# The first sequence's norm is spread over the partitions by TensorE, weights are rounded by ScalarE, and the engines' orders are new

### What is the reference?

```python
def mx_quant(x):                      # blocks of 32 along the contraction axis
    amax = max(abs(block))
    scale = exp2(floor(log2(amax)) - 6)
    return clip(round(block / scale), -128, 127) * scale

x = x + rwkv(layernorm(x), Wr, Wk, Wv, Wg, Wo, ...)    # 32 heads of 16
x = x + attention(layernorm(x), ctx, ctx)              # 32 query heads on 8 key heads
h = bf16(layernorm(bf16(layernorm(x))) * ln_w + ln_b)
h = bf16(mx_quant(h) @ mx_quant(W1) + b1)
x = x + bf16(a + bf16(mx_quant(gelu(h)) @ mx_quant(W2) + b2))   # a = bf16(layernorm(x))
```

### What does the change do?

TensorE spreads sequence 0's norm: it multiplies the norm's column, broadcast as the stationary operand, with the identity, and ScalarE copies the result out of PSUM. Later sequences keep the way through DRAM, and their counts of the semaphore go down by one. The rounding of the weights (adding a large constant and taking it away again) is now two ScalarE passes, and the bound at 127/32 moved to VectorE's last pass. All engines' lists, and SyncE's list of transfers, are in another order; the diff shows the start of ScalarE's and GpSimd's.

```diff
         def norms_to_all(e, n):
-            e.wait_ge(sem("row_norm"), 16 * (n + 1))
+            e.wait_ge(sem("row_norm"), 16 * n)
...
         def _(e):                                      # TensorE
+            def first_norms():
+                e.wait_ge(sem("act_rs_q"), 3)
+                for k in range(2):
+                    done = e.matmul(bank_a[:, k * T:(k + 1) * T], norm_q[:, k:k + 1].to_broadcast([P, P]), ident[:, :],
+                                    start=True, stop=True)
+                done.then_inc(sem("pe_norms"), 1)
...
+            first_norms()
             centre_values()
+            project("k", 0, bank_b, "dve")
             project("r", 0, bank_a, "pool")
-            project("k", 0, bank_b, "dve")
...
             def w12_quantise(n):                       # VectorE
                 key, w = f"w{n % 2}", wst[n % 2]
-                e.wait_ge(sem("pool_w_scale"), n + 1)
-                e.tensor_scalar(w, w, TOP, MAGIC32, ALU.min, ALU.add).then_inc(sem("dve_w_round"), 1)
-                e.wait_ge(sem("dve_w_round"), n + 1)
+                e.wait_ge(sem("act_w_round"), 2 * n + 2)
...
-                e.scalar_tensor_tensor(blocks(wq[n % 2]), blocks(w), MAGIC32, per_block(pow2[key], 32),
-                                       ALU.subtract, ALU.mult).then_inc(sem("dve_w_q"), 1)
+                e.scalar_tensor_tensor(blocks(wq[n % 2]), blocks(w), TOP, per_block(pow2[key], 32),
+                                       ALU.min, ALU.mult).then_inc(sem("dve_w_q"), 1)
...
+            def first_norms_copied():                  # ScalarE
+                e.wait_ge(sem("pe_norms"), 1)
+                e.activation(norms[:, :, :].rearrange("p t k -> p k t"), bank_a[:, 0:2 * T].rearrange("p (k t) -> p k t", k=2),
+                             ACT.Copy).then_inc(sem("norms"), 16)
...
+            def w12_rounded(n):
+                w = wst[n % 2]
+                e.wait_ge(sem("pool_w_scale"), n + 1)
+                for i in range(2):
+                    if i:
+                        e.wait_ge(sem("act_w_round"), 2 * n + 1)
+                    e.activation(w, w, ACT.Identity, bias=magic[:, i:i + 1]).then_inc(sem("act_w_round"), 1)
...
             rstd_exp("q", 0)
-            norms_out(e, 0)
+            first_norms_copied()
             rates()
-            norms_to_all(e, 0)
+            w12_rounded(0)
+            w12_rounded(1)
             decays(0)
             decays(1)
+            w12_rounded(2)
+            w12_rounded(3)
             centred()
             later_loads()
...
             for n in range(11, 27):                    # ScalarE, two table loads fewer in each round
...
                 queries_x(n - 3)
+                gate_in(n - 2)
                 e.preload_act_table_set(TABLE_GELU)
+                gate_tanh(n - 2)
                 gelu(n - 5, 3)
-                gate_tanh(n - 2)
+                gelu(n - 5, 2)
                 e.preload_act_table_set(TABLE_EXP)
                 rstd_log("q", n)
-                gate_in(n - 2)
-                e.preload_act_table_set(TABLE_GELU)
-                gelu(n - 5, 2)
-                e.preload_act_table_set(TABLE_EXP)
...
             bonuses(0)                                 # GpSimd
-            normalise_q(0)
             w12_scaled(0)
             w12_scaled(1)
             bonuses(1)
             w12_scaled(2)
             w12_scaled(3)
-            mixed(0, "g")
+            normalise_q(0)
             mixed(0, "r")
             w12_scaled(4)
+            mixed(0, "g")
```

More of the change, by code:

```diff
@@ L320, in _ @@
             load("Wg", wt["Wg"][:, :, :], weights["Wg"])
+            load_w12(2)
             w12_turned(0)
-            load_w12(2)
             load_w12(3)
             w12_turned(1)
+            w12_turned(2)
             load_w12(4)
+            load_w12(5)
+            load_turned(1)
+            norms_out(e, 1)
             next_x(2)
-            w12_turned(2)
+            norms_to_all(e, 1)
             w12_turned(3)
-            norms_out(e, 1)
-            load_ctx(0)
-            load_turned(1)
@@ L332, in _ @@
-            load_w12(5)
-            norms_to_all(e, 1)
             load_w12(6)
             w12_turned(4)
+            load_turned(2)
             earlier_values(0)
-            w12_turned(5)
[L338 to L343, removed]
+            w12_turned(6)
+            load_w12(8)
+            load_w12(7)
+            norms_out(e, 2)
+            load_ctx(0)
+            earlier_values(1)
@@ L344, in _ @@
+            norms_to_all(e, 2)
+            w12_turned(5)
             load_w12(9)
+            load_w12(10)
             next_x(3)
-            w12_turned(6)
-            load_w12(10)
+            queries_spread(0)
+            w12_turned(8)
             w12_turned(7)
-            w12_turned(8)
-            load_ctx(1)
[L351 to L356, removed]
+            load_turned(3)
@@ L357, in _ @@
+            load_w12(11)
+            maxima_to_rows(0)
+            load_w12(12)
+            w12_turned(9)
+            w12_turned(10)
+            earlier_values(2)
+            load_ctx(1)
+            norms_out(e, 3)
             load_w12(13)
-            norms_out(e, 3)
             norms_to_all(e, 3)
+            even_sums(0)
+            next_x(4)
+            load_w12(14)
             w12_turned(11)
[L361 to L364, removed]
@@ L434, in _ @@
             next_x(9)
+            load_ctx(6)
+            even_sums(5)
             gelu_turned(3, 1)
+            odd_outputs(5)
             earlier_values(7)
-            odd_outputs(5)
+            queries_spread(6)
             store(3)
-            load_ctx(7)
-            queries_spread(6)
             load_turned(9)
@@ L490, in _ @@
             norms_to_all(e, 27)
+            load_ctx(25)
+            even_sums(24)
+            gelu_turned(22, 1)
+            odd_outputs(24)
             earlier_values(26)
-            gelu_turned(22, 1)
             next_x(28)
-            odd_outputs(24)
-            load_ctx(26)
             queries_spread(25)
             store(22)
-            load_turned(28)
             maxima_to_rows(25)
             hidden_turned(24)
+            norms_out(e, 28)
+            load_turned(28)
+            gelu_turned(23, 0)
+            load_ctx(26)
+            norms_to_all(e, 28)
             even_sums(25)
-            norms_out(e, 28)
-            gelu_turned(23, 0)
-            norms_to_all(e, 28)
             next_x(29)
+            gelu_turned(23, 1)
+            odd_outputs(25)
             earlier_values(27)
-            gelu_turned(23, 1)
-            load_turned(29)
-            odd_outputs(25)
             queries_spread(26)
-            load_ctx(27)
             store(23)
             maxima_to_rows(26)
+            load_turned(29)
+            norms_out(e, 29)
             hidden_turned(25)
+            gelu_turned(24, 0)
+            load_ctx(27)
             even_sums(26)
-            gelu_turned(24, 0)
-            norms_out(e, 29)
+            earlier_values(28)
             norms_to_all(e, 29)
@@ L780, in _ @@
             scores_max(0, 0)
+            e.wait_ge(sem("dve_x1"), 1)
+            values_r(1, 0)
+            e.wait_ge(sem("dve_mx0"), 1)
+            scores_r(1, 1)
+            e.wait_ge(sem("act_expv"), 1)
+            turn_maxima(0)
             e.wait_ge(sem("dve_vz"), 2)
             project("r", 2, bank_a, "pool")
[L783 to L788, removed]
+            values_r(1, 1)
+            e.wait_ge(sem("dve_Ra1"), 2)
+            scores_x(0, 0)
+            e.wait_ge(sem("act_neg"), 1)
+            head_variance(1)
             e.wait_ge(sem("act_rT"), 3)
             project_v(2)
-            values_r(1, 1)
-            e.wait_ge(sem("act_neg"), 1)
-            head_variance(1)
             e.wait_ge(sem("act_gt"), 2)
@@ L814, in _ @@
             scores_max(1, 1)
+            e.wait_ge(sem("act_kT"), 3)
+            project("g", 2, bank_b, "pool")
+            e.wait_ge(sem("act_oT1"), 1)
+            turn_sums(0)
             e.wait_ge(sem("dve_x1"), 2)
             values_r(2, 0)
-            e.wait_ge(sem("act_oT1"), 1)
-            turn_sums(0)
+            e.wait_ge(sem("dve_mx1"), 2)
+            scores_max(1, 0)
             e.wait_ge(sem("dve_rd"), 1)
             turn_out(0)
-            e.wait_ge(sem("dve_mx1"), 2)
-            scores_max(1, 0)
+            e.wait_ge(sem("dve_vz"), 3)
+            project("r", 3, bank_a, "pool")
+            e.wait_ge(sem("dve_nm"), 1)
+            turn_maxima(1)
+            e.wait_ge(sem("dve_mx0"), 2)
+            scores_r(2, 1)
             e.wait_ge(sem("act_gt"), 3)
@@ L876, in _ @@
             project("r", 4, bank_a, "pool")
+            values_r(3, 1)
+            e.wait_ge(sem("dve_Ra1"), 4)
+            scores_x(2, 0)
             e.wait_ge(sem("act_gt"), 4)
@@ L896, in _ @@
             project_out(3)
+            e.wait_ge(sem("dve_ze1"), 2)
+            up(1, 3, bank_b)
             e.wait_ge(sem("act_oT0"), 3)
```

(122 more changed lines are left out.)

648 lines of the change are left out of this document (306 added, 342 removed).

### Where does the old version spend its time?

One profiled execution on the slowest core, in us unless ns is written; L12 is line 12 of the kernel. 1 busy time (PEld: TensorE's weight loads), 2 busy tenths in 40 slices (PEclk: granted clock), 3 DMA queues, 4 the chain that ended last, 5 costly groups with the idle time before them and its releaser, 6 DMA issues.

```text
span 1401.9 us, 37590 instructions
## 1 busy us (share of the span) xinstructions
PE 1240.5 (88%) x14760; PEld 775.3 (55%) x14760; DVE 1175.5 (84%) x1960; ACT 822.5 (59%) x1547; POOL 712.3 (51%) x764
## 2 busy tenths in 40 slices
PE   2486889999999999999999999999999999999854
PEld 2364556556666655566666665556656655556411
DVE  4889788888888888888888888898888888999875
ACT  1133546656666666676666666667666656666641
POOL 3666545544555555455555455455555555454322
PEclk8698999999999999999999999999999999999977
DMA  6845523232234333422233333322323332222122
GB/s 213 209 88 116 121 64 79 59 83 56 54 69 79 80 79 79 63 57 73 62 75 76 76 80 79 79 64 56 72 61 72 76 80 60 73 63 64 48 53 49
DMA packets 151167, 109.90 MB, mean 78 GB/s; under 512 B 113744, under 2 KB 119888, under 8 KB 150224
## 3 DMA queue, kind: packets, MB, share of 16 engines
q1 hardware_dynamic: 149840, 104.22, 33.0%
q10 hardware_dynamic: 1152, 3.28, 0.7%
HBM read 49.75 MB, written 8.42 MB: 41 GB/s over the span
## 4 chain that ended last, share of the span: by engine, by line
PE 44%; DVE 19%; DMA 19%; issue 7%; POOL 7%; SPq 2%; ACT 1%; POOLq 0%; DVEq 0%; ACTq 0%
PE bank_b L620 12%; DMA norms<-row_norm 7%; PE bank_a L620 6%; DMA row_norm<-norm_q 6%; PE bank_a L610 6%; DVE xx L1651 3%; PE bank_y L674 3%; PE rt L639 2%; PE rt L691 2%; PE rt L706 2%; POOL xT L3405 2%; POOL xT L3403 2%; PE bank_o L712 2%; DVE mix_k L1658 2%; DMA gmem<-w 2%
## 5 line engine op out<-in xcount | busy, mean ns | idle before, releaser
L3444 POOL TENSOR_TENSOR gmem<-gmem,unit_g 128x1024 bf16<-128x1024 bf16 x64 | 123.8, 1935 | 149.9 <-DVE unit_g L1765 149.9
L1712 DVE TENSOR_REDUCE negm<-rt 128x16 f32<-128x2048 f32 x64 | 145.0, 2265 | 19.4 <-PE rt L691 19.2
L620 PE MATMUL bank_a<-mix_r,w_Wr 128*128 128x128 f32 x1024 | 128.0, 285 | 34.6 <-POOL mix_r L3393 34.6
L620 PEld LDWEIGHTS bank_a<-mix_r,w_Wr 128*128 128x128 f32 x1024 | 122.4, 199 | 45.9 <-POOL mix_r L3393 34.5
L742 PE MATMUL bank_y<-w2q,gmem 128*128 128x512 bf16 x512 | 125.6, 391 | 24.0 <-DMA gmem<-gmem 23.8
L620 PE MATMUL bank_b<-mix_g,w_Wg 128*128 128x128 f32 x1024 | 124.3, 280 | 22.5 <-DVE z_bf L1798 22.5
L3435 POOL TENSOR_TENSOR gt<-gt,yT 128x512 f32<-128x512 f32 x32 | 52.1, 1629 | 169.6 <-ACT yT L2739 169.6
L2761 ACT ACTIVATE pT<-rt 128x2048 f32<-128x2048 f32 x64 | 119.7, 1870 | 26.5 <-PE rt L706 25.1
L620 PEld LDWEIGHTS bank_b<-mix_g,w_Wg 128*128 128x128 f32 x1024 | 118.4, 194 | 26.8 <-DVE z_bf L1798 24.8
L3403 POOL TENSOR_TENSOR xT<-xt,norms 128x512 f32<-128x512 f32 x32 | 41.2, 1289 | 169.6 <-DMA norms<-row_norm 165.7
L620 PEld LDWEIGHTS bank_b<-mix_k,w_Wk 128*128 128x128 f32 x1024 | 119.6, 195 | 1.9 <-issue 1.9
(11 more groups left out here) (211 smaller groups left out, 2901.0 us busy)
## 6 DMA issues: line engine op xcount, KB each, us to landing
qx<-qdense SPq DMA_DIRECT2D x64, 224.0 KB, 3.8
context<-ctx SPq DMA_DIRECT2D x32, 384.0 KB, 3.7
xin<-x SPq DMA_DIRECT2D x32, 256.0 KB, 3.4
xt<-x_turned SPq DMA_DIRECT2D x32, 256.0 KB, 2.9
gmem<-w SPq DMA_DIRECT2D x16, 512.0 KB, 4.7
out<-x SPq DMA_DIRECT2D x32, 256.0 KB, 2.0
vp<-vz SPq DMA_DIRECT2D x32, 128.0 KB, 3.6
odense<-oT SPq DMA_DIRECT2D x128, 32.0 KB, 2.0
```

Of the source, the lines that this page charges most:

```text
L620: done = e.matmul(bank[:, m * T:(m + 1) * T], wt[f"W{name}"][:, c, m * P:(m + 1) * P], mix[name][:, c, :], start=(c == 0), stop=(c == KT - 1))
L1712: e.tensor_reduce(negm[:, 0:H].rearrange("p (g a j) -> p g j a", g=4, a=2)[:, :, 2 * i:2 * i + 2, :], rt[:, :].rearrange("p (g j a s) -> p ...
L3444: e.tensor_tensor(blocks(half), blocks(half), per_block(unit[f"g{i}"], 32), ALU.mult).then_inc(sem(f"pool_gsc{i}"), 1)
```

### What were the times without the change?

| what | us |
|---|---|
| median of 3 runs (1398.93 to 1404.39) | 1403.77 |
| the profiled execution's own time | 1403.7 |
| its span in the profile | 1401.9 |
| TensorE matmul busy | 1240.5 (88%) |
| VectorE busy | 1175.5 (84%) |
| ScalarE busy | 822.5 (59%) |
| GpSimd busy | 712.3 (51%) |

### What did the forecast say?

TensorE was taken to bound the steady stage, busy 575.3 of 600 us, with the change acting in the first 60 us. Prologue 16, rounding +4 and -4, and loop 2 summed to 18 us, giving 1386 us, range 1370 to 1401.

### What happened to the run time?

The changed kernel took 1367.28 us (median of 4 runs, 1364.66 to 1371.5) beside 1403.43 us for the kernel before. In a later call the same two kernels took 1360.26 and 1382.31 us, ratio 0.9853 (0.9825 to 0.9880). The size of the gain differs between calls, mostly by the kernel before: it took from 1382 to 1403 us in four of them.

A forecast was written before the change was run, and what follows sets the result against it.

The forecast's parts named there:

- new orders should move little in the loop: Steady stage: loop matmuls stay the same and TensorE bounds it, so new orders and fewer table loads gain only 2 us.
- Fewer table loads would not matter: ScalarE in the steady stage: it is not the limit, so fewer table loads move little; counted within the 2 us.
- The prologue: First 60 us: earlier weight scaling, 10 to 11 us sooner, saves about 16 us at TensorE's first wait, for mix_r.
- The first mix: Prologue: the first mix comes near 38 to 40 us instead of 55, after normalising near 32 us.
- spreading the norm by TensorE frees GpSimd for the weights: Prologue: two small matmuls and a copy replace nearly 17 us of transfers; scaling of piece 0 starts near 14 us.
- 4 us gained and 4 us lost: Weight rounding: VectorE loses 11 us over 16 pieces, ScalarE gains 30 us; 4 us gained, 4 lost in later weight waits.
- Slower by late weights and a falling clock: First feed-forward: ScalarE's rounding delays evictions and weights, TensorE's clock falls in gaps, ending near 1412 us; slower, chance 0.09.

### Why was the prediction wrong?

The forecast was 1386 us, a gain of 18; the kernel took 1367.28, a gain of 36. The direction was right, the range missed.

**The main cause of the measured gain is the new orders of the engines' lists.** With the norm through DRAM and the rounding on VectorE as before, and only the orders new, the kernel took 1365.92 us beside 1360.26 for the changed kernel and 1382.31 for the kernel before, all in one call on one chip: 16.4 of 22.1 us. The one step of them that the runs single out is a transfer in SyncE's loop, the gathering of the even sums of the attention. It stood ahead of the next norm's way to DRAM, and waited there for ScalarE. Moved alone in the kernel before, it gave 8.6 us by the medians (1387.01 beside 1395.64) and cut TensorE's waits for `z_bf`, the VectorE result that frees the gate projection's PSUM bank, from 12.7 to 1.3 us between 400 and 1000 us. Put back alone in the changed kernel's loop, it made 1399.91 us beside 1395.64 for the kernel before: the gain was gone. That is more than the transfer was worth in the old order: a round of the loop was then longer than before the change (39.98 against 39.14 us). What the other new orders gave was not taken apart.

**The step that failed: that new orders should move little in the loop, because its matmuls stay the same, counted at 2 us.** By the one trace of each kernel the term measured 16.6 us over 16 rounds (39.14 us a round before, 38.10 after). By another trace of the same old loop, in the kernel before with only the first norm spread by TensorE (38.63 us a round), it measured 8.5 us. TensorE was 96% busy from 640 to 1240 us, and the remaining 4% was taken for granted as lost; that 4% was the gain to be had (578.6 us busy of 600 from 440 to 1040 us before, 592.8 after). The list of the costliest groups had it in the open: 22.5 us of TensorE's idle time ahead of the gate projection, put down to `z_bf`. Followed back, that wait ends at a norm read from DRAM that had queued behind an unrelated transfer.

**A part of the miss lies in the kernel before.** It took 1403.43 us in the first call and 1382.31 in a later one, where the changed kernel took 1360.26 and the gain was 22 us, only 4 more than forecast. So the size of the miss differs between calls. That the loop gained several times 2 us holds with either trace.

**Fewer table loads would not matter: right.** With the two loads a round put back, the kernel took 1367.49 us.

**The prologue: 16 us forecast, 16.3 us at the fourth sequence's landmark, in part by luck.** The first mix was put at 38 to 40 us, and TensorE's first projection started at 39.98 instead of 55.1. But that lead did not carry on. At VectorE's `first_sum(0)`, the first sequence's sum after the attention, 3.3 us of it were left, and 11.5 us came anew between `first_sum(0)` and `first_sum(1)`: 46.3 us lay between them before, 34.8 after, and 36.2 with the orders alone. So the later part belongs to the orders and not to the norm or the rounding; which of the orders is open. The reason given was half right too. It was said that spreading the norm by TensorE frees GpSimd for the weights. In the old order it does: alone it gave 11.9 us. But the new order puts four scalings ahead of the norm anyway, and there the same trip through DRAM left the first projection at 39.96 us. In the new orders the trip is not what holds that projection.

**Rounding on ScalarE: "4 us gained and 4 us lost".** The gain was counted from VectorE's 0.69 us a piece. What the traces show is another effect: without the rounding ahead of them ScalarE's six later loads go out at 20 us instead of 34, piece 3 of the weights lands 18.0 us after its issue instead of 4.8, and the first projection starts at 53.1 us instead of 39.8. That the loads delay the piece is argued from the trace; they were not moved alone. In the end time the norm by TensorE and the rounding on ScalarE are together worth 5.7 us, measured in one call, and the intervals of the two ratios overlap. A pass took 1.15 us; 0.93 had been estimated from a row that was cited as rows 3 and stands in rows 2.

**Slower by late weights and a falling clock:** it did not come. The granted clock over the whole span was 0.967, 0.963 before.

### What carries over to other kernels?

When an engine is 96% busy in the steady stage, as TensorE was here, follow its few waits back to the last transfer, and ask what stands ahead of that in the issuing engine's list: a list whose entries wait in order makes each entry's condition one of all behind it. Here one such entry was worth 8.6 us in the old order and 32 us in the new one. Read the diff of the engine that only issues transfers as closely as the others, and put what is needed late behind what is needed soon. Two remedies for one wait do not add: test a part alone in the old kernel and undone in the new one, in one call on one chip, before giving it the gain.

### What did the runs show of the hardware?

- VectorE's subtraction of 128x512 in f32 took 0.68 us with GpSimd idle, 1.74 us when GpSimd's addition of the same size (1.27 us) started with it, and 0.98 us when 0.43 us of that addition were left. With the norm's read issued 2.9 us sooner behind `hqT` (4.3 instead of 7.2 us) the median fell from 1740 to 684 ns.
- The kernel before took 1403.43, 1395.64, 1392.69 and 1382.31 us in four calls, a spread of 1.5% that the changed kernel (1367.28 and 1360.26) shows only by 0.5%. Why is open; it is why the gain is 36 us in one place and 22 in another.
- 512 KB of weights landed in 4.8 us, and in 18.0 us when 3 MB of other loads had been issued around them.
- A table load of ScalarE took 1283 ns, and two more of them in each of 16 rounds left the time where it was (1367.49 us, beside 1367.28 us without them in another call).
